# A head written out for ten sequences instead of six, with the weight loads reordered

**Profile.** How to read it: one execution, slowest core, us unless ns; L and a number is a source line. 1 busy time by engine, 2 the same in 40 slices (tenths; PEclk the granted TensorE clock), 3 DMA queues, 4 the chain that set the end, 5 groups by cost and what they waited for, 6 DMA issues and landing times.

```text
span 533.7 us, 13792 instructions
## 1 busy us (share of the span) xinstructions
PE 493.7 (93%) x3628; PEld 400.4 (75%) x3628; DVE 472.8 (89%) x1267; ACT 329.5 (62%) x752; POOL 272.0 (51%) x365
## 2 busy tenths in 40 slices
PE   6959899879999999999999979899999999999966
PEld 4748666557777777777776667788888888888965
DVE  2688999979999999999999799999999999999961
ACT  6654776757777777877777859454545445454420
POOL 2486656545444544455446255555555555555540
PEclk9988999999999999999999989999999999999987
DMA  8910010111111111111121210212212211221111
GB/s 275 335 39 28 13 37 29 35 57 49 49 52 52 52 47 49 52 46 50 46 65 44 50 36 27 76 43 59 59 49 59 59 50 48 59 59 49 41 39 43
DMA packets 31914, 32.13 MB, mean 60 GB/s; under 512 B 4144, under 2 KB 30096, under 8 KB 31888
## 3 DMA queue, kind: packets, MB, share of 16 engines
q1 hardware_dynamic: 31888, 31.82, 20.0%
HBM read 23.09 MB, written 8.71 MB: 60 GB/s over the span
## 4 chain that ended last, share of the span: by engine, by line
PE 69%; DVE 11%; issue 4%; ACT 2%; DMA 0%; POOL 0%; DVEq 0%; SPq 0%; ACTq 0%; POOLq 0%
PE bank L153 28%; PE bank_a L153 16%; PE bank L795 5%; PE bank L807 4%; PE bank L1447 4%; PE bank L786 4%; PE bank L820 2%; PE bank_b L838 2%; PE bank_a L754 1%; PE bank_b L1455 1%; PE bank_a L758 1%; DVE bank L1233 1%; DVE var L983 1%; DVE fh L1221 0%; ACT pt L883 0%
## 5 line engine op out<-in xcount | busy, mean ns | idle before, releaser
L883 ACT ACTIVATE pt<-bank 113x452 f32<-113x452 f32 x128 | 60.9, 553 | 38.5 <-PE bank L795 38.2
L1301 POOL TENSOR_TENSOR h_deq<-fh,fhb 128x704 f32<-128x704 f32 x29 | 40.4, 1392 | 67.2 <-DVE fhb L1172 64.7
L153 PE MATMUL bank<-wgu_hi,fx_hi 128*128 128x512 f32 x174 | 66.8, 384 | 1.8 <-DVE fx_lo L1225 1.8
L153 PE MATMUL bank<-wgu_lo,fx_hi 128*128 128x512 f32 x174 | 66.1, 380 | 0.0
L153 PE MATMUL bank<-wgu_hi,fx_lo 128*128 128x512 f32 x174 | 66.0, 379 | 0.0
L960 POOL TENSOR_TENSOR rope<-rope 113x512 f32<-113x512 f32 x32 | 41.3, 1292 | 32.7 <-DVE rope L999 32.5
L953 POOL TENSOR_TENSOR rope<-rope,columns 113x256 f32<-113x256 f32 x64 | 48.8, 779 | 16.2 <-DVE rope L991 16.2
L153 PE MATMUL bank_a<-wd_hi,fh_hi 128*128 128x256 f32 x174 | 53.6, 308 | 2.3 <-DVE res L1179 2.3
L153 PE MATMUL bank_a<-wd_hi,fh_lo 128*128 128x256 f32 x174 | 50.6, 291 | 0.0
L153 PE MATMUL bank_a<-wd_lo,fh_hi 128*128 128x256 f32 x174 | 50.5, 290 | 0.0
L153 PE MATMUL bank<-wqkv_hi,xo_hi 128*113 128x512 f32 (+1 forms) x128 | 47.5, 371 | 3.1 <-DVE wgu_lo L465 2.5
(11 more groups left out here) (181 smaller groups left out, 1501.8 us busy)
## 6 DMA issues: line engine op xcount, KB each, us to landing
xb<-h_dram SPq DMA_DIRECT2D x29, 129.0 KB, 2.1
rb<-h_dram SPq DMA_DIRECT2D x29, 128.0 KB, 2.1
h_dram<-h SPq DMA_DIRECT2D x32, 112.9 KB
out<-res SPq DMA_DIRECT2D x28, 128.0 KB, 1.7
px<-in_patches SPq DMA_DIRECT2D x9, 384.0 KB, 9.4
hx<-in_txt SPq DMA_DIRECT2D x32, 77.0 KB
hr<-in_txt SPq DMA_DIRECT2D x32, 77.0 KB
wf<-in_wgu SPq DMA_DIRECT2D x1, 1408.0 KB, 14.0
```

The costliest lines, as they stand in the source:

```text
L153: last = pe.matmul(dst, a(k), w(k), start=(start and n == 0), stop=(n == len(passes) - 1))
L883: act.activation(pt[0:T, r, :, :].rearrange("p s t -> p (s t)"), sc_ps[r][0:T, :], ACT.Exp, scale=1.0 / math.sqrt(HD)).then_inc(m["exp_mad ...
L1301: pool.tensor_tensor(blocks(h_deq[:, 0:INTER], BLK), blocks(h_code[:], BLK), spread(h_scale[:], BLK), ALU.mult).then_inc(f["h_deq"], 1)
```

**Old kernel.**

| | before |
|---|---|
| median of 3 executions | 536.42 us (536.14 to 537.23) |
| the profiled execution, its own time | 535.42 us |
| span of its trace | 533.7 us, 13792 instructions |
| busy: PE, DVE | 493.7 us (93%), 472.8 us (89%) |
| busy: ACT, POOL | 329.5 us (62%), 272.0 us (51%) |
| chain that ended last | PE 69%, DVE 11%, issue 4%, ACT 2% |
| moved in the first two fortieths of the span (13.3 us each) | 275 and 335 GB/s |
| mean TensorE clock granted | 0.981 of full |

**Task.**

```python
def fp4_quant_dequant(x):
    xb = x.reshape(shape[:-1] + (shape[-1] // BLOCK, BLOCK))
    scale = jnp.max(jnp.abs(xb), axis=-1, keepdims=True) / 6.0
    scale = jnp.maximum(scale, jnp.float32(1e-12))
    xn = xb / scale
    idx = jnp.searchsorted(_MID, jnp.abs(xn))
    q = _GRID[idx] * jnp.sign(xn) * scale
    return q.reshape(shape)
...
h = tokens(x)                               # layernorm, einsum with Wp, + bp, layernorm
h = jnp.concatenate([h, txt], axis=1)       # (32, 113, 256)
h = h + attention(_layernorm(h))            # 8 heads x 2 softmaxes, difference by lambda
h = h + fp4_linear(silu(gate) * up, w_down) # gate, up = fp4_linear(_layernorm(h), ...)
```

**Patch.** The head now covers ten sequences, and the loop begins with sequence 10. The down weights (720 KB) are the first load; the gate and up weights, one transfer of 1408 KB before, come as one of 6 blocks of rows ahead of the attention weights and one of 5 after patch tile 3. `w_scales` (two small operations for each of three batches) and `qkv_low` (two operations) move from POOL to DVE. All five lists of the head are written anew; DVE's now begins with the two pieces of the down weights. The loop's body, the transition and the feed-forward loop are untouched.

```diff
-        LOOP = (6, NSEQ - 4)
+        LOOP = (10, NSEQ - 4)
...
+            def load_gate_up(n, j0, j1):
+                sp.dma_start(wf[:, j0 * D:j1 * D].rearrange("p (j n) -> p j n", j=j1 - j0),
+                             wgu[j0 * P:j1 * P, :].rearrange("(j p) n -> p j n", p=P)).then_inc(wgu_loaded[n], 16)
+
+            sp.dma_start(wf[:, NJ * D:NW].rearrange("p (r n) -> p r n", r=KD),
+                         wdown.rearrange("(r p) n -> p r n", p=P)).then_inc(k["wdown_loaded"], 16)
             patch_tile(0)
...
             sp.dma_start(rows[:], bias_rows.partition_broadcast(P)).then_inc(k["rows_loaded"], 16)
+            load_gate_up(0, 0, 6)
...
             patch_tile(2)
-            sp.dma_start(wf[:, NJ * D:NW].rearrange("p (r n) -> p r n", r=KD),
-                         wdown.rearrange("(r p) n -> p r n", p=P)).then_inc(k["wdown_loaded"], 16)
...
             patch_tile(3)
+            load_gate_up(1, 6, NJ)
             patch_tile(4)
-            sp.dma_start(wf[:, 0:NJ * D].rearrange("p (j n) -> p j n", j=NJ),
-                         wgu.rearrange("(j p) n -> p j n", p=P)).then_inc(k["wgu_loaded"], 16)
...
-                dve.wait_ge(k["wdown_loaded"] if n < KD else k["wgu_loaded"], 16)
+                dve.wait_ge(k["wdown_loaded"] if n < KD else wgu_loaded[batch_of(n) - 1], 16)
...
+            def w_scales(i):
+                b = batch_blocks(i)
+                dve.wait_ge(k["w_amax"], BATCHES[i][-1] + 1)
+                dve.tensor_scalar(wshort[:, b], wamax[:, b], SHORT / 6.0, MIN_SCALE, ALU.mult,
+                                  ALU.max).then_inc(k["w_short"], 1)
+                dve.tensor_scalar(wscale[:, b], wamax[:, b], -1.0 / 6.0, -MIN_SCALE,
+                                  ALU.mult, ALU.min).then_inc(k["w_scale"], 1)
...
+            def qkv_low(c):
+                dve.wait_ge(k["qkv_high"], c + 1)
+                dve.tensor_tensor(wqkv_lo[:, c, :], wqkv_raw[:, c, :], wqkv_hi[:, c, :].bitcast(F32),
+                                  ALU.subtract).then_inc(k["qkv_low"], 1)
...
         def vector_prologue(dve, p, a):
-            p.variances(-1); p.centre_weights(0); p.newton_step(-1); p.centre_weights(1); p.w_maxima(0)
-            p.w_maxima(1); p.add_bias(0); p.w_inverse(0); p.token_bias(0); p.token_sums(0); p.variances(0)
...
+            p.w_maxima(0); p.w_maxima(1); p.w_scales(0); p.w_inverse(0); p.w_round(0); p.w_codes(0); p.variances(-1)
+            p.w_maxima(2); p.w_maxima(3); p.w_maxima(4); p.centre_weights(0); p.centre_weights(1); p.newton_step(-1)
...
```

More of the change, by code:

```diff
@@ L255, in xo_chunks @@
             return slice(0 if one(s) else KD, 2 * KD if one(s - OD) else KD)
[L257 removed]
+        names = ("columns_loaded rows_loaded lambdas_loaded qkv_loaded wdown_loaded zero_set pad_stored "
                  "ident_ready b1_spread wp_gained wp_averaged wp_centred bias_multiplied bias_ready ones_set patch_stats "
@@ L265, in early_fusion @@
         wp_loaded = [sem(f"t_wp_loaded{i}") for i in range(2)]
+        wgu_loaded = [sem(f"t_wgu_loaded{i}") for i in range(2)]
         px_loaded = [sem(f"t_px_loaded{i}") for i in range(PT)]
@@ L358, in front_sync @@
             patch_tile(3)
+            load_gate_up(1, 6, NJ)
             patch_tile(4)
-            sp.dma_start(wf[:, 0:NJ * D].rearrange("p (j n) -> p j n", j=NJ),
-                         wgu.rearrange("(j p) n -> p j n", p=P)).then_inc(k["wgu_loaded"], 16)
-            for i in range(5, PT):
-                patch_tile(i)
+            patch_tile(5)
+            patch_tile(6)
+            patch_tile(7)
+            patch_tile(8)
             sp.wait_ge(k["zero_set"], 1)
@@ L525, in patch_square @@
             def patch_square(i):
+                if i == 0:
+                    act.wait_ge(k["ones_set"], 5)
                 act.wait_ge(k["patch_stats"], 2 * i + 1)
@@ new lines, in tensor_prologue @@
+            p.patch_transposes(2); p.average_weights(0); pe.wait_ge(k["patch_copied"], 2); p.patch_transposes(3)
+            pe.wait_ge(k["patch_copied"], 3); p.patch_transposes(4); p.turn_values(0); p.project(0)
+            pe.wait_ge(k["wp_centred"], 2); pe.wait_ge(k["bias_ready"], 1); p.average_attention(0)
+            pe.wait_ge(k["token_biased"], 1); p.project(1); pe.wait_ge(k["patch_copied"], 4); p.patch_transposes(5)
+            pe.wait_ge(k["patch_copied"], 5); p.patch_transposes(6); pe.wait_ge(k["wv_copied"], 1)
@@ new lines, in tensor_prologue @@
+            pe.wait_ge(k["patch_copied"], 10); p.patch_transposes(11); pe.wait_ge(k["patch_copied"], 11)
+            p.patch_transposes(12); a.transposes(1, 1); pe.wait_ge(k["wproj_high"], 1)
+            pe.wait_ge(k["wproj_low"], 1); a.v(0, 0); a.transposes(2, 0); pe.wait_ge(k["patch_copied"], 12)
+            p.patch_transposes(13); a.qk(1, 1); pe.wait_ge(k["token_biased"], 5); p.project(5)
+            pe.wait_ge(k["wqkv_centred"], 2); a.qk_transposes(0, 0); a.v(1, 1); pe.wait_ge(k["patch_copied"], 13)
@@ new lines, in tensor_prologue @@
+            p.patch_transposes(14); a.transposes(3, 1); a.qk(2, 0); pe.wait_ge(k["patch_copied"], 14)
+            p.patch_transposes(15); pe.wait_ge(k["patch_copied"], 15); p.patch_transposes(16)
+            pe.wait_ge(k["token_biased"], 6); p.project(6); pe.wait_ge(k["patch_copied"], 16)
+            p.patch_transposes(17); a.qk_transposes(1, 1); a.transposes(4, 0); pe.wait_ge(k["patch_copied"], 17)
+            pe.wait_ge(k["patch_copied"], 18); pe.wait_ge(k["token_biased"], 7); a.masks(0, 0); a.scores(0, 0)
@@ new lines, in tensor_prologue @@
+            a.qk(3, 1); pe.wait_ge(m["exp_made"], 1); p.project(7); a.pv(0, 0); a.pv_transposes(0, 0)
+            pe.wait_ge(k["token_biased"], 8); a.masks(1, 1); a.scores(1, 1); a.v(2, 0); a.qk_transposes(2, 0)
+            pe.wait_ge(m["exp_made"], 5); p.project(8); a.pv(1, 1); pe.wait_ge(m["kt_copied"], 3)
+            pe.wait_ge(m["q_blocked"], 3); p.w_transposes(0); a.pv_transposes(1, 1)
+            pe.wait_ge(k["token_biased"], 9); a.masks(2, 0); a.scores(2, 0); a.qk(4, 0); a.transposes(5, 1)
@@ new lines, in tensor_prologue @@
+            a.v(5, 1); a.qk_transposes(5, 1); a.pv(4, 0); pe.wait_ge(m["kt_copied"], 6)
+            pe.wait_ge(m["q_blocked"], 6); p.w_transposes(3); a.project(2, 0); a.pv_transposes(4, 0); a.masks(5, 1)
+            a.qk(7, 1); a.scores(5, 1); a.transposes(8, 0); a.v(6, 0); pe.wait_ge(k["w_low"], 4)
+            a.qk_transposes(6, 0); a.pv(5, 1); a.project(3, 1); a.masks(6, 0); a.pv_transposes(5, 1)
+            pe.wait_ge(m["kt_copied"], 7); pe.wait_ge(m["q_blocked"], 7); p.w_transposes(4); a.scores(6, 0)
@@ new lines, in tensor_prologue @@
+            pe.wait_ge(m["kt_copied"], 9); pe.wait_ge(m["q_blocked"], 9); p.w_transposes(7); a.qk(10, 0); a.v(9, 1)
+            a.pv(8, 0); pe.wait_ge(k["w_low"], 8); a.qk_transposes(9, 1); a.transposes(11, 1); a.pv_transposes(8, 0)
+            a.masks(9, 1); pe.wait_ge(m["kt_copied"], 10); pe.wait_ge(m["q_blocked"], 10); p.w_transposes(8)
+            a.scores(9, 1); a.project(6, 0); a.qk(11, 1); pe.wait_ge(k["w_low"], 9)
+        def vector_prologue(dve, p, a):
+            p.w_maxima(0); p.w_maxima(1); p.w_scales(0); p.w_inverse(0); p.w_round(0); p.w_codes(0); p.variances(-1)
+            p.w_maxima(2); p.w_maxima(3); p.w_maxima(4); p.centre_weights(0); p.centre_weights(1); p.newton_step(-1)
+            p.w_scales(1); p.add_bias(0); p.w_inverse(1); p.w_round(1); p.token_bias(0); p.token_sums(0)
+            p.variances(0); p.lambda_dots(0); p.newton_step(0); p.token_apply(0); p.centre_attention(0)
+            p.centre_attention(1); p.token_bias(1); p.token_sums(1); p.variances(1); p.w_codes(1); p.newton_step(1)
+            p.token_apply(1); p.qkv_low(0); p.token_bias(2); p.w_maxima(5); p.projection_low(0); p.token_sums(2)
+            a.ln_sums(0, 0); p.variances(2); p.qkv_low(1); p.newton_step(2); p.token_apply(2); a.ln_variance(0, 0)
+            p.token_bias(3); p.token_sums(3); p.variances(3); a.ln_sums(1, 1); a.xo_low(0, 0); p.w_round(2)
+            p.newton_step(3); a.newton_step(-1, 1); p.token_apply(3); a.ln_variance(1, 1); p.token_bias(4)
+            a.qk_sums(0, 0); p.token_sums(4); a.xo_low(1, 1); p.variances(4); a.newton_step(0, 0); a.scale_qk(0, 0)
+            p.newton_step(4); a.cosines(0, 0); a.ln_sums(2, 0); a.ln_variance(2, 0); a.qk_sums(1, 1); a.xo_low(2, 0)
+            a.ln_sums(3, 1); p.token_apply(4); a.newton_step(1, 1); a.scale_qk(1, 1); a.ln_variance(3, 1)
+            p.token_bias(5); p.lambda_sum(0); a.cosines(1, 1); p.token_sums(5); p.variances(5); a.qk_sums(2, 0)
+            a.xo_low(3, 1); p.newton_step(5); p.token_apply(5); a.newton_step(2, 0); p.token_bias(6)
+            a.scale_qk(2, 0); p.token_sums(6); p.w_maxima(6); p.w_maxima(7); a.ln_sums(4, 0); p.variances(6)
+            a.ln_variance(4, 0); a.cosines(2, 0); p.newton_step(6); p.w_scales(2); p.token_apply(6); p.w_round(3)
```

(86 more changed lines are left out.)

142 lines of the change are left out of this document (18 added, 124 removed).

**Estimate beforehand.** DVE was taken to bound the kernel from about 50 us to the loop, PE in the loop. Terms -1.8 - 4.1 + 3.0 + 1.0 - 0.9 = -2.8 us took 536.4 to 533.6 us, range 529.8 to 538.0.

**Effect.** Faster: a run takes 1.5% less time than it did.

The changed kernel takes 528.24 us (527.32 to 530.14, 4 runs) beside 536.83 us (536.14 to 537.29, 4 runs) for the kernel before: a ratio of 0.985, with a 95% interval of 0.983 to 0.9869. It is faster by 8 to 8.6 us.

The account below looks back on a forecast made before the run.

Parts of the forecast that it names:

- The new order: In the head's rewritten lists: with the gaps at the entry of the loop, it may give 0.9 us.
- the gaps at the loop's entry: Where the head passes into the loop: counted with the new order in one gain of 0.9 us.
- The four terms that the prediction had for the start: Start: down weights first -4.1, work given to DVE +3.0, late first patch tile +1.0, entry gaps and new order -0.9 us.
- DVE is full and PE has gaps: From about 50 us to the loop: in one 10 us stretch DVE is busy 9.58 and PE 8.83.
- Room for the weight work in four more sequences: Head of ten sequences: DVE's 7% loop slack gives room for 4 x 0.45 = 1.8 us of weight work.
- The down weights first: At the start: maxima, roundings and inverse fill idle DVE, taking about 4.1 us out of the full stretch later.
- the later patches: At the start: 720 KB ahead of the first patch tile take 2.1 us, delaying the token chain; charged 1.0 us.
- 3.0 us for work given to DVE: On DVE: two low parts from POOL cost 1.9 us, six small scale operations about 1.1 us.
- The strongest way to the other side: First 35 us: token chain sets the time, late patches and waiting DVE cost 3 us; about 540 us; slower: chance 0.22.

**Why the prediction was wrong.**

The prediction was 533.6 us, 2.8 us less than before, with a range of 529.8 to 538.0; the kernel took 528.24 us, 8 to 8.6 us less than before. The direction was right, and the size was off by a factor of three.

The main cause of the measured outcome is the new start, that is, everything up to the first `o_apply` (the last vector step of a sequence's attention), which comes at 71.0 us instead of 81.4. With that start alone, and the old order and six sequences behind it, the kernel took 529.94 us beside 535.79, a ratio of 0.9896, 5.6 of the 8 us. The ten-sequence order alone, behind the old start, gave 0.9974, 1.4 us.

Inside the start the traces give this account of DVE, the vector engine. Up to 19 us it is busy for 10.82 us instead of 6.47, because the down weights' work now fills its idle time. From 19 us to the first `o_apply` it is busy for 45.95 us instead of 55.10, though work of 3.2 us was given to it. The larger part of this fall is time that DVE instructions spent held, each lasting until a GpSimd instruction beside it had ended: 16 with 9.9 us above their usual durations before, 6 with 2.9 us after, so 7.0 us less. DVE's idle time in that second part fell from 7.30 to 6.05 us.

Two more runs bear on whether held time costs the kernel time. With GpSimd's work in the start of the kernel before cut by 9.4 us and DVE's order unchanged, held time fell by 2.2 us, the first `o_apply` came 3.3 us earlier and the kernel took 0.9933 of its time, 3.6 us less. With only the order from 28 us to the first `o_apply` changed, held time fell by 4.3 us, the first `o_apply` came 4.3 us earlier with DVE's idle time nearly the same, and the kernel took 0.9964, 1.9 us less. Both fit, and neither proves it: in the first GpSimd's results also came earlier, in the second everything in the stretch was reordered, and the same start differs by 1 to 2 us from one trace to the next. How the 5.6 us of the new start divide between held instructions and filled idle time was read from the traces and not isolated.

Point by point:

- The new order, 0.9 us won, put together with the gaps at the loop's entry: this is the step that failed, the mis-sized term of the sum. No row stood behind it. The four terms that the prediction had for the start (4.1 won, 3.0 and 1.0 lost, 0.9 won) come to 1.0 us won, and the new start alone gave 5.6 us. What they leave out are the 7.0 us of held time that the new start removed in the trace, 5.4 of them also in the run with the eight small operations put back on GpSimd (9.9 to 4.5 us).
- "DVE is full and PE has gaps" is the reading behind it: busy time was taken for work that can only be moved or spread. In the stretch from 90 to 100 us, from which the 9.58 busy of 10 us came, no instruction is held; ahead of it, from 19 us to the first `o_apply`, 9.9 of 55.10 busy microseconds were time behind GpSimd. The trace of the kernel before would have told it: one kind of step over 128x256 elements took 704 ns on average there, and 412 ns when nothing held it.
- Room for the weight work in four more sequences, 1.8 us: about right, 1.4 us measured. A sequence takes 7.0 us in the loop, by its `o_apply`, and not the 6.5 us that the prediction got from counting exponentials in a window.
- The down weights first, 4.1 us won and 1.0 us for the later patches: the loads alone made the kernel slower, 1.0032 or 1.7 us, and the first token step is 2.4 us later in the changed kernel (21.4 against 19.0 us). As an account of DVE the 4.1 us are near the trace: ahead of 19 us it does 4.4 us more, 3.4 without the scale operations given to it. What they are worth by themselves was not measured: the new order from 28 us on brought only a third of the gain without them, but that run lacked the rest of the new first 28 us too.
- 3.0 us for work given to DVE: the eight operations (two low parts and six scale operations) took 3.2 us on DVE in the changed kernel. Whether they cost the kernel anything stays open. Put back on GpSimd, they left it at 527.26 us (0.9821 against 0.985, intervals that overlap and do not exclude 3 us), with 1.6 us more held time.
- The strongest way to the other side, a DVE that stands at the first rounding and patches that come late: both happened (a wait of 2.55 us before the first rounding, the first token step 2.4 us later), and the third token tile was ahead all the same (30.7 against 38.3 us).

The half clock of TensorE in the kernel before, from 36.7 to 43.5 us, is gone from the changed kernel's head, and its price stays open as a second candidate. With eleven calls moved so that token tile 2 goes ahead of sequence 0's layer norm, the half clock lasted 3.4 us instead of 6.8, DVE stayed as full and as much held as before (16 instructions, 10.3 us), and the kernel took 538.0 us, a ratio of 1.0017: nothing was gained. The changed kernel with the eight operations back on GpSimd had 3.4 us of half clock in its start and was as fast as without. No run took the whole stretch away from the old order.

Of the lead of 10.4 us at the first `o_apply` 9.1 are left at the last one and 8.1 at the end. Behind the last one, where both kernels run the same code, the changed kernel has one more stretch at half clock. The window from 320 to 340 us, kernel before and then kernel after (length, then busy time and instructions of PE, PEld, DVE, ACT, POOL, then the granted clock):

```profile
320.00:340.00 20.00, 16.93 (x109) 14.77 (x109) 19.41 (x51) 14.96 (x24) 10.57 (x15) 1.00 0.14 38
```

```profile
320.00:340.00 20.00, 17.82 (x108) 16.14 (x107) 18.08 (x45) 11.04 (x18) 10.03 (x12) 0.91 0.18 54
```

The windows lie at different points of the work by about 9 us, so the extra half clock is seen there (0.91 against 1.00), and its price is not. That last part took 219.1 and 220.1 us in these two traces and 217.0 to 221.0 us in all ten, so the 1.0 us need not come from the change.

**What to carry to other kernels.**

When an engine is full, compare the mean duration of its instructions with the shortest of the same shape before taking the busy time for work: the difference can be waiting that another order removes. Look on GpSimd for what began just before the long ones. In a hand-written list, try GpSimd's long instructions beside vector reductions and vector waits, not just ahead of the small chained steps: 9.1 us of added work did no harm there. Count the load order and the list as one change: here the loads alone lost 1.7 us, the order from 28 us on alone won 1.9 us, and the whole new start won 5.6 us.

**What the runs showed of the hardware.**

A DVE step over 128x2 elements that takes 0.16 us lasted 1.05 us when a GpSimd product of 1.06 us had begun 0.02 us before it, and one step over 128x256 elements of 0.41 us lasted 1.46 us behind a GpSimd subtraction of 1.84 us, the low part of the attention weights. Adding 9.1 us of GpSimd work to the start changed neither the held time (2.9 and 3.2 us) nor the time of the kernel (0.985 and 0.9841), while removing 9.4 us from the other order saved 3.6 us. In these runs the amount of GpSimd work said little about the time, and its place among the vector instructions fits it better.
